# A graph layer and a dense attention on one core: attention scores as whole-array matmuls, and attention of two key blocks in every second entry

## The edit

Queries of a head are kept as one tile of 128 partitions, high part on its own 64 and low part on the other 64. Keys are kept twice: one tile with the high part on both halves (the second half is copied by a DMA that ScalarE issues), one with the low part on the head's half and zeros on the other. A head's scores are then two matmuls on all 128 rows. Since a tile belongs to one head, the split runs as two instructions of 64 partitions each on ScalarE and two on VectorE. Projections move to other entries, so that only two of the three pairs' tiles are held at a time. The multiplication by the values is done for two blocks together in even entries, ahead of the transposes. ScalarE takes an entry's exponentials ahead of the copy. A head's scores wait only for the row maximum of the same head.

```diff
-        self.s_hi = [self.at(f"a_s_hi{i}", [P, APAIRS, N], F32R, 8 * weight + i * part) for i in range(2)]
-        self.s_lo0 = self.at("a_s_lo0", [P, APAIRS, N], F32R, 8 * weight + 2 * part)
...
+        inside = [self.at(f"a_half{i}", [P, N], F32R, 8 * weight + i * piece) for i in range(9)]
+        outside = [behind(f"a_half{9 + i}", [P, N], F32R, 2 * part + i * piece) for i in range(3)]
+
+        self.q_both = [inside[0:2], inside[4:6]]
+        self.k_twice = [inside[2:4], [inside[8], outside[0]]]
+        self.k_rest = [inside[6:8], outside[1:3]]
...
+HALF = (slice(0, P // 2), slice(P // 2, P))
+
+
+def score_slot(b, g):
+    return (b.parity + g) % 2
+
+
+def split_hi(act, le, f, n, bank):
+
+    g, i = n // 2, n % 2
+    out = (le.q_both, le.k_twice)[i][score_slot(f, g)]
+    for a in range(2):
+        own = HALF[a]
+        act.activation(out[a][own, :], bank[own, :], ACT.Identity, bias=le.b_cols[own, i, g:g + 1]
+                       ).then_inc(le.qk_hi.sem, 1)
+
+
+def split_lo(dve, le, f, n, bank):
+
+    g, i = n // 2, n % 2
+    hi = (le.q_both, le.k_twice)[i][score_slot(f, g)]
+    lo = (le.q_both, le.k_rest)[i][score_slot(f, g)]
+    for a in range(2):
+        own, to = HALF[a], HALF[1 - a if i == 0 else a]
+        dve.wait_ge(le.qk_hi.sem, le.qk_hi.done(f, 2 * n + a + 1))
+        dve.scalar_tensor_tensor(out=lo[a][to, :], in0=bank[own, :], scalar=le.b_cols[own, i, g:g + 1],
+                                 in1=hi[a][own, :], op0=ALU.add, op1=ALU.subtract).then_inc(le.qk_lo.sem, 1)
+
+
+def double_keys(act, le, f, g):
+
+    act.wait_ge(le.qk_hi.sem, le.qk_hi.done(f, 4 * g + 4))
+    act.sem_inc(le.alone_act, 1)
+    for a in range(2):
+        tile = le.k_twice[score_slot(f, g)][a]
+        act.dma_start(tile[HALF[1 - a], :].bitcast(F32), tile[HALF[a], :].bitcast(F32)).then_inc(le.twice_in[g].sem, 16)
+
+
+def clear_rest(pool, le):
+    for slot in le.k_rest:
+        for a in range(2):
+            pool.memset(slot[a][HALF[1 - a], :].bitcast(F32), 0.0).then_inc(le.rest_clear, 1)
+    pool.wait_ge(le.rest_clear, 4)
...
-        V_AT = (0, 1, 2, 3)
-        LAST_QK_AT = (4, 5)
+        V_AT = {2: (0, 1), 3: (2, 3)}
+        OWN_QK_AT = {0: 2, 1: 3, 4: 4, 5: 5}
+        OWN_DOUBLE_AT = {2: 1, 6: 2}
         TRANSPOSE_AT = {6: (0, 1), 7: (2,)}
-        QK_AT = (8, 9, 10, 11)
-        PROJECT_AT = (6, 7, 8, 10)
+        NEXT_QK_AT = {8: 0, 9: 1}
+        NEXT_DOUBLE_AT = {10: 0}
+        PROJECT_AT = (6, 7, 10, 11)
...
             def slot(att, f, tail, pre):
                 for e in range(E):
+                    if att is not None and e in OWN_DOUBLE_AT:
+                        double_keys(act, le, att, OWN_DOUBLE_AT[e])
+                    if f is not None and e in NEXT_DOUBLE_AT:
+                        double_keys(act, le, f, NEXT_DOUBLE_AT[e])
+                    if att is not None:
+                        exponentials(att, e, 0)
+                        exponentials(att, e, 1)
                     turned = entry_at(att, tail, e, NT)
                     if turned is not None:
                         evacuate(*turned)
                     pair = pair_at(att, tail, e, 5)
                     if pair is not None:
                         context_hi(*pair)
-                    if att is not None:
-                        exponentials(att, e, 0)
-                        exponentials(att, e, 1)
                     for step, lag in ((store_rdn, 1), (spread_rdn, 2)):
                         pair = pair_at(att, tail, e, lag)
                         if pair is not None:
                             step(*pair)
-                    if att is not None and e in V_AT:
-                        values(att, V_AT.index(e))
-                    if att is not None and e in LAST_QK_AT:
-                        front_qk(att, 2 * (APAIRS - 1) + LAST_QK_AT.index(e))
+                    if att is not None:
+                        for t in V_AT.get(e, ()):
+                            values(att, t)
+                        if e in OWN_QK_AT:
+                            front_qk(att, OWN_QK_AT[e])
...
                 if t == 0:
-                    pe.wait_ge(qk_hi.sem, qk_hi.done(b, 2 * g + 2))
-                    pe.wait_ge(qk_lo.sem, qk_lo.done(b, 2 * g + 2))
-                pe.wait_ge(max_done.sem, max_done.done(b, 2 * e))
+                    pe.wait_ge(qk_hi.sem, qk_hi.done(b, 4 * g + 4))
+                    pe.wait_ge(qk_lo.sem, qk_lo.done(b, 4 * g + 4))
+                    pe.wait_ge(le.twice_in[g].sem, le.twice_in[g].done(b, 32))
                 cols = slice(t * P, (t + 1) * P)
-                for i, (q, k) in enumerate(((s_hi[0], s_hi[1]), (s_hi[0], s_lo[1]), (s_lo[0], s_hi[1]))):
-                    for a in range(2):
-                        rows = slice(64 * a, 64 * a + AE)
-                        mm = pe.matmul(ps_s[a][:, :], q[rows, g, cols], k[rows, g, :], start=i == 0, stop=i == 2)
-                        if i == 2:
-                            mm.then_inc(score_ready.sem, 1)
+                at = score_slot(b, g)
+                for a in range(2):
+                    pe.wait_ge(max_done.sem, max_done.done(b, 2 * e + a - 1))
+                    q = le.q_both[at][a][:, cols]
+                    pe.matmul(ps_s[a][:, :], q, le.k_twice[at][a][:, :], start=True, stop=False)
+                    pe.matmul(ps_s[a][:, :], q, le.k_rest[at][a][:, :], start=False, stop=True
+                              ).then_inc(score_ready.sem, 1)
...
-                    for step, lag in ((turn_prob, NT), (attend, NT + 1)):
-                        entry = entry_at(att, tail, e, lag)
-                        if entry is not None:
-                            step(*entry)
-                    if att is not None and e in V_AT:
-                        values(att, V_AT.index(e))
-                    if att is not None and e in LAST_QK_AT:
-                        front_qk(att, 2 * (APAIRS - 1) + LAST_QK_AT.index(e))
+                    if e % 2 == 0:
+                        for lag in (NT + 2, NT + 1):
+                            entry = entry_at(att, tail, e, lag)
+                            if entry is not None:
+                                attend(*entry)
+                    entry = entry_at(att, tail, e, NT)
+                    if entry is not None:
+                        turn_prob(*entry)
+                    if att is not None:
+                        for t in V_AT.get(e, ()):
+                            values(att, t)
+                        if e in OWN_QK_AT:
+                            front_qk(att, OWN_QK_AT[e])
...
```

More of the change, by code:

```diff
@@ L167, in __init__ @@
         self.hT_lo = behind("a_hT_lo", [P, KT, N], F32R, part)
-        self.s_lo1 = behind("a_s_lo1", [P, APAIRS, N], F32R, 2 * part)
+        piece = 4 * N
+        inside = [self.at(f"a_half{i}", [P, N], F32R, 8 * weight + i * piece) for i in range(9)]
[3 more added lines that the diff above has]
+        self.k_rest = [inside[6:8], outside[1:3]]
+        self.rest_clear = sem("rest_clear")
+        self.twice_in = [Steps(sem(f"twice_in{g}"), 32) for g in range(APAIRS)]
         self.mask = [behind(f"a_mask{i}", [P, NT, N], BF16, 3 * part + 2 * i * NT * N) for i in range(2)]
@@ L195, in __init__ @@
         self.qk_ready = steps("qk_ready", 2 * APAIRS)
-        self.qk_hi = steps("qk_hi", 2 * APAIRS)
-        self.qk_lo = steps("qk_lo", 2 * APAIRS)
+        self.qk_hi = steps("qk_hi", 4 * APAIRS)
+        self.qk_lo = steps("qk_lo", 4 * APAIRS)
         self.front_bank = [ctx.enter_context(nc.psum_tensor(f"a_ps_f{i}", [P, 512], F32)) for i in range(2)]
@@ L380, in first_qk @@
         pe.wait_ge(le.const_lo, 2)
-    if n >= 2:
-        pe.wait_ge(le.qk_hi.sem, le.qk_hi.done(FIRST, n - 1))
-        pe.wait_ge(le.qk_lo.sem, le.qk_lo.done(FIRST, n - 1))
     g, i = n // 2, n % 2
@@ L393, in first_qk_hi @@
 def first_qk_hi(act, le, n):
-    g, i = n // 2, n % 2
     if n == 0:
@@ L398, in first_qk_hi @@
     act.wait_ge(le.qk_ready.sem, le.qk_ready.done(FIRST, n + 1))
-    act.activation(le.s_hi[i][:, g], le.front_bank[(n + 1) % 2][:, :], ACT.Identity,
-                   bias=le.b_cols[:, i, g:g + 1]).then_inc(le.qk_hi.sem, 1)
+    split_hi(act, le, FIRST, n, le.front_bank[(n + 1) % 2])
 def first_qk_lo(dve, le, n):
[L404 to L408, removed]
+    split_lo(dve, le, FIRST, n, le.front_bank[(n + 1) % 2])
 class Parts:
@@ L575, in _ @@
             for s in (gate_out, hmean_out, g_out, *g_in, le.raw_in, le.gate_in, le.h0_in, le.x_in, le.hmean_in,
-                      le.x1_out, le.adj_in):
+                      le.x1_out, le.adj_in, *le.twice_in):
                 sp.sem_inc(s.sem, s.credit)
@@ L747, in slot @@
                     norm_rstd(pool, le, FIRST)
+                if at == LAST:
+                    pool.wait_ge(hm_ready.sem, hm_ready.done(att, 1))
+                    clear_rest(pool, le)
             graph_slots(slot)
@@ L887, in lead @@
                         first_transposed_hi(act, le, k)
```

(32 more changed lines are left out.)

## The program it belongs to

```python
h = jnp.maximum(_layernorm(x, axis=-1), 0.0)
q = _heads(h @ Wq + bq)
k = _heads(h @ Wk + bk)
v = _heads(h @ Wv + bv)
scores = jnp.einsum('bhqd,bhkd->bhqk', q, k) / np.sqrt(HEAD_SIZE)
bias = jnp.where(graph_mask, 0.0, NEG)[:, None]
probs = jax.nn.softmax(scores + bias, axis=-1)
ctx = jnp.einsum('bhqk,bhkd->bhqd', probs, v)
ctx = ctx.transpose(0, 2, 1, 3).reshape(S, H)
x = x + ctx @ Wf + bf
```

## Where the time went without the edit

| what | value |
|---|---|
| median of 3 runs | 1937.37 us (1935.91 to 1942.39) |
| the profiled execution's own time | 1941.65 us |
| its span | 1939.5 us |
| TensorE, VectorE, ScalarE, GpSimd busy | 1805.1, 1440.1, 1040.4, 539.8 us |
| 1320 to 1380 us, in the dense half: TensorE, VectorE, ScalarE busy | 58.33, 42.70, 37.32 us |
| granted TensorE clock in that stretch | 1.00 |
| 1060 to 1840 us: TensorE waits for a row maximum | 9.9 us, 23 times |
| 1060 to 1840 us: TensorE waits for an exponential | 8.4 us, 11 times |

### Profiler output for the unedited kernel

How to read it: one execution, slowest core, us unless ns; L and a number is a source line. 1 busy time by engine, 2 the same in 40 slices (tenths; PEclk the granted TensorE clock), 3 DMA queues, 4 the chain that set the end, 5 groups by cost and what they waited for, 6 DMA issues and landing times.

```text
span 1939.5 us, 30372 instructions
## 1 busy us (share of the span) xinstructions
PE 1805.1 (93%) x9744; PEld 1122.9 (58%) x9744; DVE 1440.1 (74%) x2877; ACT 1040.4 (54%) x2392; POOL 539.8 (28%) x474
## 2 busy tenths in 40 slices
PE   4999999999999999778999999999999999999996
PEld 3555555555555555435666666666666666666664
DVE  2888899998999999755767766676667666767652
ACT  4455555554455555326665666566656655665551
POOL 0000111111111011015543654365346534653000
PEclk9999999999999999998999999999999999999997
DMA  3433533334454343413133134323422331332011
GB/s 91 141 131 131 188 132 135 137 137 153 137 207 137 137 153 116 153 58 120 55 130 130 50 106 138 104 76 103 141 81 83 119 139 65 102 119 82 24 38 60
DMA packets 103152, 220.23 MB, mean 114 GB/s; under 512 B 10114, under 2 KB 72084, under 8 KB 102996
## 3 DMA queue, kind: packets, MB, share of 16 engines
q1 hardware_dynamic: 93396, 205.31, 30.8%
q10 hardware_dynamic: 9600, 12.99, 1.9%
HBM read 154.32 MB, written 63.95 MB: 113 GB/s over the span
## 4 chain that ended last, share of the span: by engine, by line
PE 35%; issue 7%; ACT 6%; DVE 5%; DMA 2%; ACTq 1%; DVEq 0%; POOL 0%; SPq 0%
PE a_ps_f L1540 12%; PE a_ps_p L1593 7%; PE a_ps_o L1606 6%; PE a_ps_s L1582 6%; PE a_ps_m L1540 3%; ACT a_prob L1486 2%; DVE a_raw L325 2%; ACT a_h L307 2%; DMA a_rdn_all<-rdn_rows_scratch 1%; DVE a_prob L1672 1%; DMA rdn_rows_scratch<-a_rdnT 1%; ACTq L1462 1%; ACT a_guest L294 1%; ACT a_s_hi L1450 1%; DVE a_res L1710 0%
## 5 line engine op out<-in xcount | busy, mean ns | idle before, releaser
L1174 DVE SCALAR_TENSOR_TENSOR g_prob<-g_g_all,g_qb,g_adjT 128x512 f32<-128x512 f32 x768 | 546.1, 781 | 74.8 <-PE g_ps_o L1042 74.5
L1042 PE MATMUL g_ps_o<-g_prob,g_h 128*33 128x512 f32 x1536 | 356.5, 600 | 9.2 <-DVE g_prob L1174 9.2
L1486 ACT ACTIVATE a_prob<-a_prob,a_neg_max 128x512 f32<-128x512 f32 x384 | 273.5, 714 | 126.7 <-DVE a_neg_max L1672 126.7
L1672 DVE CUSTOM_DVE_ANT_0 a_prob<-a_ps_s,a_mask 128x512 f32<-128x512 f32 x384 | 249.1, 686 | 80.1 <-PE a_ps_s L1582 79.3
L1593 PE MATMUL a_ps_p<-a_ident,a_prob 128*128 128x128 f32 x1536 | 211.4, 281 | 16.8 <-ACT a_prob L1486 16.8
L1593 PEld LDWEIGHTS a_ps_p<-a_ident,a_prob 128*128 128x128 f32 x1536 | 165.8, 142 | 90.6 <-issue 60.5
L1659 DVE SCALAR_TENSOR_TENSOR a_s_lo<-a_ps_f,a_b_cols,a_s_hi 128x512 fp32r<-128x512 f32 x92 | 69.1, 751 | 193.2 <-ACT a_s_hi L1450 157.8
L1606 PE MATMUL a_ps_o<-a_probT,a_v 128*64 128x512 f32 x768 | 208.8, 622 | 2.4 <-DVE a_context L1697 2.4
L1042 PEld LDWEIGHTS g_ps_o<-g_prob,g_h 128*33 128x33 f32 x1536 | 84.0, 111 | 213.2 <-issue 175.4
L725 POOL TENSOR_TENSOR g_rstd<-g_mv,a_minus_half 128x4 f32<-128x4 f32 x16 | 23.4, 1464 | 638.6 <-DVE g_mv L1094 623.8
L1492 ACT ACTIVATE a_probT<-a_ps_p 128x512 f32<-128x512 f32 x192 | 114.1, 594 | 140.4 <-PE a_ps_p L1593 140.1
(11 more groups left out here) (156 smaller groups left out, 3744.9 us busy)
## 6 DMA issues: line engine op xcount, KB each, us to landing
g_g_all<-g_rows_scratch SPq DMA_DIRECT2D x96, 512.0 KB, 5.7
raw_scratch<-g_raw SPq DMA_DIRECT2D x16, 794.0 KB, 4.9
a_raw<-raw_scratch SPq DMA_DIRECT2D x16, 794.0 KB, 7.2
g_xin<-x SPq DMA_DIRECT2D x16, 768.0 KB, 7.2
h_scratch<-g_h SPq DMA_DIRECT2D x16, 768.0 KB, 3.3
gate_scratch<-g_gate SPq DMA_DIRECT2D x16, 768.0 KB, 7.4
a_gate<-gate_scratch SPq DMA_DIRECT2D x16, 768.0 KB, 8.9
a_h<-h_scratch SPq DMA_DIRECT2D x16, 768.0 KB, 9.5
```

Of the source, the lines that this page charges most:

```text
L1042: pe.matmul(ps_o[pr % 2][64 * a:64 * a + GE + 1, :], h2[att.parity][:, m, h], prob[:, n % 8], start=m == 0, stop=m == NT - 1).then_inc(pro ...
L1174: dve.scalar_tensor_tensor(out=prob[:, n % 8], in0=g_all[:, g_slot(b, pr) + a], scalar=qb[p][:, m, h:h + 1], in1=adjT[p][:, m], op0=ALU.ma ...
L1486: act.activation(tile, tile, ACT.Exp, bias=neg_max[:, h, t:t + 1], scale=-1.0, accum_out=den[:, h, t:t + 1]).then_inc(exp_done.sem, 1)
L1672: dve.tensor_tensor_reduce(out=prob[:, prob_slot(b, g, t, a)], in0=ps_s[a][:, :], in1=mask[b.parity][:, t], scale=-1.0 / AE ** 0.5, scalar ...
```

## On the chip

Run time went up by 3.1%.

The changed kernel takes 1997.79 us (1991.49 to 1999.89, 4 runs) against 1936.97 us before: 3.1% longer, ratio 1.0306, 95% interval 1.0284 to 1.0329. The prediction was 1927 us, faster, with a range that ended at 1955.

What follows compares the result with a forecast made beforehand. The prediction took TensorE to bound the dense half: 1937 us, less 20 for fewer changes of array use, plus 10 for VectorE's added split instructions, gave 1927 us, between 1895 and 1955.

Steps and rivals of the forecast that it cites:

- Mostly that hides: Halved splits: six more VectorE instructions of 751 ns per batch, 4.5 us, mostly hidden; 10 us taken, 24 at most.
- TensorE's gain: Dense half: 0.44 us saved per pair of entries, 42 us over 96 pairs, or nil; 20 us taken.
- a reason that half held: Eight changes of array use per pair, about 0.15 us each; two left if only tiled blocks cost, otherwise five.
- Whole-array scores: Scores as four whole-array passes instead of three concurrent ones of 0.23 us: 0.46 us more per pair of entries.
- TensorE sets the pace: Dense half: TensorE busy 58 to 59 of every 60 us, chain on it except up to 27 us a batch.
- The strongest way to end slower: Transposes keep their price and VectorE's added 24 us all lies on the path: 1960 us; slower overall had 0.33.

## Looking back

### Why the prediction was wrong

**The main cause.** A split writes the high part (ScalarE) or the low part (VectorE) of projected queries or keys out of PSUM. On 64 partitions it takes as long as on 128, 748 against 751 ns on VectorE and 681 against 689 on ScalarE. So splitting by heads adds six instructions on each engine per batch, and most lie where these two engines, not TensorE, set the pace. With the splits whole and all else as changed (a measure of time only, since the parts then don't lie where the scores need them), the kernel took 1912.0 us instead of 1997.8: the halves cost 86 us, more than the whole loss of 61. Put alone into the kernel before, they cost 37 us.

**The step that failed: "Mostly that hides, but in entries 4 and 5 VectorE already leads: 1.5 us more per batch, 24 us at most; I take 10".** A batch is worked off in entries 0 to 11. The number of instructions and their length were right; the 10 us, and even the 24, stand against 86 measured. What was wrong is where they hide. In entries 8 to 10 they do: those entries take 6.06, 3.85 and 5.4 us with halves or whole. In the others they don't: entries 0 to 7 together take 50.1 us with halves and 45.8 whole, entry 11 takes 4.6 and 3.4, and the time from batch to batch falls from 70.0 to 64.4 us. I had priced entries 4 and 5 alone, as the kernel before has its late splits there. But the change also moves two projections to entries 0 and 1, and in entry 0 VectorE takes the next batch's statistics, 2.5 us, between the split and the next maximum. And I priced VectorE only. On ScalarE the second half delays what stands behind it: with VectorE's splits whole but ScalarE's halved, so that VectorE waits for both halves, the kernel still took 1970 us.

**A term left out: ScalarE's new order.** I gave it no price. With the exponentials ahead of the copy and of the context's high part, the context's high part comes late, and VectorE waits 1.6 us for it in three entries per batch. With the old order alone put back the kernel took 1959.6 us, 38 less; with whole splits as well, 1896.6 instead of 1912.0, 15 less. That kernel, 40 us below the kernel before, has the rest of the change and neither of the two causes.

**TensorE's gain was undersized, by a reason that half held.** I took 20 us, between nothing and 42. Where nobody waits, two entries with a projection of queries or keys each took 2 x 5.20 us before and 6.06 + 3.85 us after: 0.49 us per pair, an estimate of 47 us if all 96 pairs gained it. Whole-array scores cost 0.92 us against 0.89, as reckoned. The transposes do charge something to the first projection behind them (mean 363 against 336 ns in the groups that come first and later), but take less from their start to that projection, 0.79 against 1.02 us to the attention that stood behind them before. The Trainium skill, "TensorEngine Tiling (Array Packing)", section "Key Properties", says that a change of tiling mode drains TensorE; the gap of about 0.10 us before the scores and behind them in the trace before (the transposes start at 1304.53, 0.33 us after the last score matmul, where 0.23 is steady) agrees with it, and the gap ahead of the scores is gone after where a projection stands before them.

**"TensorE sets the pace" was too broad.** Its 58 to 59 busy us of 60 were an average over two kinds of entries. The chain of the kernel before already left TensorE for up to 27 us of a batch, 5 of which are a return to it:

```profile
1333.17 1.80 PE a_ps_f L1540 x9
...
1336.87 2.50 ACT a_h L307 x4
...
1347.23 1.63 DVE a_raw L325
...
1362.48 0.96 PE a_ps_s L1582 x6
```

That stretch is entries 3 to 7, and the halves put alone into that kernel cost their 2.1 us a batch in entries 5 to 7 and nothing in 8 to 11. In the changed kernel with attention multiplied block by block again, the time was no different, 1999.7 us: the clock came back to 1.00 and TensorE's waits moved from maxima to transposes, 0.8 us a batch came back in entries 0 to 7, and 1.3 were lost in entries 8 to 11, to waits at the transposes and to more changes of array use (how much to each was not parted). What the pairing brings once the splits are whole was not tried.

**The strongest way to end slower** that I named, transposes that keep their price and all of VectorE's added time on the path, 1960 us, was right in its second half. It was too mild, as it gave no price to ScalarE's added instructions and new order.

### What to carry to other kernels

A layout that splits an elementwise instruction by partitions doubled its price here (748 ns for each half, 751 for the whole); weigh that against the engine's list in the very entries where it will stand, not against its mean busy share. Before saving time on the busiest engine, find the stretch of each period in which the chain runs through other engines: there the saving can be lost, and an added instruction counts. When order is changed on one engine, follow what stands behind the moved work on the engines that wait for it.

### What the runs showed of the hardware

Half the partitions saved next to no time in the splits: VectorE 748 ns for 64x512 against 751 for 128x512, ScalarE 681 against 689. The Trainium skill, "VectorE: DVE Perf Modes", section "Why `tensor_reduce` can't reduce along partition axis", has each partition as a pipeline of its own that streams along the free dimension; VectorE's two figures agree.

The granted clock fell beside TensorE's waits for maxima. It was 0.79 from 1310 to 1318 us after, a mean over the stretch, behind 1.81 us of idle, and attention's eight matmuls took 3.63 instead of 1.94 us; 1.00 is the upper of its two levels, 2.4 GHz. In the changed kernel that cost nothing on balance. The clock fell in every batch but one between the third and the fourteenth, in turn in entry 2 (0.81; 8.84 us instead of 7.27) and in entry 6 (0.79; 8.19 instead of 7.53). But entries 2 to 5 together take 25.0 us with the low clock and 25.1 without, entries 6 and 7 together 13.2 either way: TensorE waited that much less further on. (The one batch without a fall took 69.3 us, 0.7 less, but the same batch is as much shorter with attention multiplied block by block, where the clock stayed up.) It isn't so everywhere. With ScalarE's old order put back alone, a batch with the low clock in entry 2 took 67.5 to 68.1 us, one without 66.3 to 66.7.

```profile
1310.00:1318.00 8.00, 6.36 (x26) 2.80 (x27) 6.23 (x12) 4.50 (x9) 2.58 (x4) 0.79 0.14 29
```
